# Two attentions and a quantised feed-forward on one core: projections a stretch earlier, maxima beside the group before, side work dealt out anew

### What does this kernel compute?

```python
x = x + attn_a(layernorm(x))     # 16 heads that share one 16-wide q = k: one 1024x1024 score matrix
x = x + ffn(layernorm(x))
x = x + attn_b(layernorm(x))     # 16 heads, q and k of 16 content + 32 rotary columns
x = x + ffn(layernorm(x))

def attn_b(x):                   # latents: kv_c (64), q_c (128)
    kv_c = rmsnorm(x @ W_kv) * g_kv;  q_c = x @ W_q
    q = concat(q_c @ W_qdec, rope(q_c @ W_qrope))     # "project" makes q, k of one group of 4 heads
    k = concat(kv_c @ W_kdec, rope(x @ W_krope))
    v = kv_c @ W_vdec                                 # "values"
    return softmax(causal(q @ k.T / sqrt(48))) @ v @ W_o

def ffn(x):
    h = silu(fp4(x) @ fp4(w_gate).T) * (fp4(x) @ fp4(w_up).T)      # 704 wide
    return fp4(h) @ fp4(w_down).T
```

### Which lines change?

Projected parts get a place in memory for each group (`rope_parts_d[g]`, `content_parts_d[g]`). A phase n loads the stack of group n+1 at its start and projects group n+2, whose parts wait in memory; groups 0 and 1 are projected in phase 3 of the batch before ("front"). Values become a task of their own. Group 0's maxima become X steps behind phase 3's exponentials, planned from 48.0 on, and X steps of other groups start after 10 exponentials where it was 32. The old feed-forward is dealt 6 and 2 tiles to phases 0 and 1, where it was 8 and 0; the new one 8 tiles to phase 2, where it was 3 and 5 in phases 2 and 3. In the last batch the old feed-forward is dealt 2, 3, 2 and 1 tiles to the four phases, and the batch's own last one runs in XU.

```diff
-E_ALONE, E_LAST = 32, 4
+E_ALONE, E_LAST = 10, 4
-LAST_STRETCH = 0.8
+FIRST_MAXIMA_AT = 48.0
-XU_FIRST, XV_FIRST = 3, 8
+XV_PARTS = (tuple(range(6)), (6, 7))
+XV_LAST_PARTS = ((0, 1), (2, 3, 4), (5, 6), (7,))
...
-    steps = [("M", i) for i in range(n_x if g == 0 else 0)] + [("N", 0)]
...
+    if g >= 0:
+        t = put("N", 0, t)
+        x = 0
+        for i in range(n_e):
+            t = put("E", i, t)
+            while g < 3 and x < n_x and x * (n_e - E_ALONE - E_LAST) < n_x * (i + 1 - E_ALONE):
+                t = put("X", x, t)
+                x += 1
+        for i in range(2):
+            t = put("O", i, t)
+    if g in (-1, 3) and more:
+        t = max(t, FIRST_MAXIMA_AT)
+        for i in range(n_x):
+            t = put("X", i, t)
...
-            return PS[:, u % (5 if kind == "M" else 3), :]
+            return PS[:, u % 3, :]
...
         def tasks(n, old, new):
+            if not new:
+                part = [feed_forward(XV, XV_LAST_PARTS[n], n == 0)]
+                return ([OUT_B, values_of(1), project_group(2), project_group(3, 1)] if n == 0 else
+                        [values_of(n + 1)] if n < 3 else []) + part
             if n == 0:
-                return ([OUT_B] if old else []) + [project_group(1)] + \
+                return ([OUT_B] if old else []) + [values_of(1), project_group(2)] + \
                     ([feed_forward(XV, XV_PARTS[0], True)] if old else [])
             if n == 1:
-                return ([feed_forward(XV, XV_PARTS[1], False)] if old and XV_PARTS[1] else []) + \
-                    [project_group(2)] + ([ATT_A] if new else [])
+                return ([feed_forward(XV, XV_PARTS[1], False)] if old else []) + \
+                    [values_of(2), project_group(3), ATT_A]
             if n == 2:
-                return [project_group(3)] + ([feed_forward(XU, XU_PARTS[0], True)] if new else [])
-            return [feed_forward(XU, XU_PARTS[1], False), LATENTS, project_group(0)] if new else []
+                return [values_of(3), feed_forward(XU, range(NT), True)]
+            return FRONT
+        FRONT = [LATENTS, values_of(0), project_group(0), project_group(1, 1)]
...
+            def spill(g, nth):
+                for side in range(2):
+                    sp.wait_ge(rlo_ready, 4 * nth + 2 * (side + 1))
+                    for j, part in enumerate((RHI, RLO)):
+                        sp.dma_start(rope_parts_d[g, side, j, :, :], part[side]).then_inc(spilled, 16)
+                    sp.wait_ge(lo_ready, 4 * nth + 2 * (side + 1))
+                    for j, part in enumerate((CHI, CLO)):
+                        sp.dma_start(content_parts_d[g, side, j, :, :], part[side][0:64, :]).then_inc(spilled, 16)
+                sp.wait_ge(spilled, 16 * SPILL_DMAS * (nth + 1))
+            def load_stack(g):
                 for side, dst in ((0, QS[g % 2]), (1, KS[g % 2])):
...
+            def front():
+                spill(0, 0)
+                load_stack(0)
+                spill(1, 1)
                 sp.wait_ge(stacked, 16 * STACK_DMAS)
             def group_phase(p, n, old, new, b):
-                extras()
-                if n == 1:
+                load_extras(n)
+                if n < 3:
+                    load_stack(n + 1)
+                if n == 1 and new:
...
-                if n < 3 or new:
-                    stack((n + 1) % 4)
                 sp.wait_ge(extras_in, 16 * 5)
+                if n < 3:
+                    sp.wait_ge(stacked, 16 * STACK_DMAS)
+                for task, args, _ in tasks(n, old, new) if n < 3 else ():
+                    if task == "project":
+                        spill(*args)
+                if n == 3 and new:
+                    front()
...
             def project(g, nth, t0, k, before):
...
-                    yield t0 + (1 + 1.4 * u + (2.2 if rope else 1.2)) * k
+                    yield t0 + (1.4 * u + (2.2 if rope else 1.2)) * k
+                    if u == 0 and nth:
+                        act.wait_ge(spilled, 16 * SPILL_DMAS * nth)
```

More of the change, by code:

```diff
@@ L25 @@
 HCH = ((0, 128), (128, 128), (256, 96))
-STACK_DMAS = 10
+STACK_DMAS, SPILL_DMAS = 10, 8
 EPS_LN, EPS_RMS = 1e-5, 1e-6
@@ L92, in one_after_another @@
             yield t
-T_LENGTH = {"M": 0.8, "N": 2.5, "E": 0.9, "X": 0.5, "O": 1.5}
-M_LAG, X_LAG, N_LAG, E_LAG, CAUSAL_LAG = 1.72, 1.0, 1.5, 0.6, 0.7
-E_ALONE, E_LAST = 32, 4
-STRETCH = {"out_b": 1.0, "project": 1.0, "ff": 3.87, "latents": 0.79, "att_a": 0.75}
+T_LENGTH = {"N": 2.5, "E": 0.9, "X": 0.5, "O": 1.5}
+X_LAG, N_LAG, E_LAG, CAUSAL_LAG = 1.0, 1.5, 0.6, 0.7
+E_ALONE, E_LAST = 10, 4
+STRETCH = {"out_b": 1.0, "values": 1.0, "project": 1.0, "ff": 3.87, "latents": 0.79, "att_a": 0.75}
 MOST_STRETCH = 1.2
-LAST_STRETCH = 0.8
+FIRST_MAXIMA_AT = 48.0
 GATE_AT, UP_AT, TANH_AT, HT_AT, HTC_AT = -0.75, -0.55, -0.42, 1.7, 1.8
@@ L109, with group_steps, put @@
 DOWN_LENGTH = 0.1
-XU_FIRST, XV_FIRST = 3, 8
+XV_PARTS = (tuple(range(6)), (6, 7))
+XV_LAST_PARTS = ((0, 1), (2, 3, 4), (5, 6), (7,))
 WT_START, WT_STEP = 20.0, 1.3
-def group_steps(g):
+def group_steps(g, more):
     n_e = n_x = G * NCH
-    steps = [("M", i) for i in range(n_x if g == 0 else 0)] + [("N", 0)]
[L120 to L131, removed]
+    steps, at = [], []
+    def put(kind, i, t):
+        steps.append((kind, i))
+        at.append(t)
+        return t + T_LENGTH[kind]
+    t = 0.0
+    if g >= 0:
[12 more added lines that the diff above has]
+            t = put("X", i, t)
+    return steps, at + [t]
+GROUPS = {(g, more): group_steps(g, more) for g in range(-1, 4) for more in (False, True)}
 def ff_times(tiles, first, alone):
@@ L151, in ff_times @@
     if first:
+        while len(pair) < 4:
+            pair.append(t)
+            t += 1.0
         for p in range(4):
@@ L434, in down_bank, with project_group, values_of @@
             return PS[:, 2, :] if alone else B7
[L436 to L450, removed]
+        OUT_B, LATENTS, ATT_A = ("out_b", (XV,), 10.5), ("latents", (), 24.0), ("att_a", (), 62.0)
+        def project_group(g, nth=0):
+            return ("project", (g, nth), 13.5)
+        def values_of(g):
+            return ("values", (g,), 1.0)
         def feed_forward(xb, tiles, first, alone=False):
@@ L471, in run_phase @@
                 library["begin"]()
[L472 to L475, removed]
+            stretch, more = 1.0, todo is FRONT or group in (0, 1, 2)
+            if todo is FRONT:
+                stretch = (FIRST_MAXIMA_AT - 2.0) / sum(STRETCH[task] * length for task, _, length in todo[:-1])
+            elif isinstance(group, int) and todo:
+                stretch = GROUPS[group, more][1][-1] / sum(STRETCH[task] * length for task, _, length in todo)
+                stretch = min(stretch, MOST_STRETCH)
             side, t0, before = [], 0.0, None
@@ L483, in run_phase @@
             if isinstance(group, int) and "attend" in library:
-                main = [library["attend"](group, any(n == "out_b" for n, *_ in todo))]
+                main = [library["attend"](group, *GROUPS[group, more], any(n == "out_b" for n, *_ in todo))]
             elif group == "weights" and "weights" in library:
@@ L536, in extras @@
                 for s in range(G):
                     sp.dma_start(KX[32 + 16 * s:48 + 16 * s, s, :],
-                                 CHK[16 * s:16 * s + 16, :]).then_inc(extras_in, 16)
-            def stack(g):
-                for side, dst in ((0, QS[g % 2]), (1, KS[g % 2])):
[L545 to L551, removed]
+                                 content_parts_d[g, 1, 0, 16 * s:16 * s + 16, :]).then_inc(extras_in, 16)
@@ L552, in stack @@
+            def load_stack(g):
+                for side, dst in ((0, QS[g % 2]), (1, KS[g % 2])):
                     for j, part in enumerate((0, 0, 1) if side == 0 else (0, 1, 0)):
-                        sp.dma_start(dst[32 * j:32 * j + 32, :, :], rope_parts_d[side, part, :, :]
+                        sp.dma_start(dst[32 * j:32 * j + 32, :, :], rope_parts_d[g, side, part, :, :]
                                      .rearrange("(s p) t -> p s t", p=32)).then_inc(stacked, 16)
                     for j, part in enumerate((0, 0) if side == 0 else (0, 1)):
-                        sp.dma_start(dst[96 + 16 * j:112 + 16 * j, :, :], content_parts_d[side, part, :, :]
+                        sp.dma_start(dst[96 + 16 * j:112 + 16 * j, :, :], content_parts_d[g, side, part, :, :]
@@ L573, in group_phase @@
                 sp.wait_ge(extras_in, 16 * 5)
+                if n < 3:
[5 more added lines that the diff above has]
+                    front()
+                if n == 3 and not new:
+                    sp.wait_ge(d_added, len(XV_LAST_PARTS[3]))
+                    store_y(b - 1, XV)
                 close(p)
@@ L607, in _ @@
             close(2)
-            stack(0)
+            front()
             close(3)
@@ L617, in _ @@
             close(16)
-            store_y(NB - 1)
+            store_y(NB - 1, XU)
         @block.gpsimd
```

(102 more changed lines are left out.)

51 lines of the change are left out of this document (23 added, 28 removed).

### What does the profiler show before the change?

The page is one execution under the profiler, slowest core; times in us unless marked ns, Lnnn a source line. Parts: engine busy times, 40 slices in busy tenths (PEclk is TensorE's granted clock), DMA queues, the critical chain, the costliest instruction groups (busy, mean ns, idle before and its releaser), DMA issues.

```text
span 4499.1 us, 58196 instructions
## 1 busy us (share of the span) xinstructions
PE 3524.9 (78%) x20618; PEld 1878.5 (42%) x20618; DVE 2765.2 (61%) x6542; ACT 1547.2 (34%) x3130; POOL 1747.9 (39%) x2542
## 2 busy tenths in 40 slices
PE   3668877888877887788877887778877788778876
PEld 2433434444444444344343443434444344434334
DVE  5735574865838657495656756476573865849437
ACT  1213333333333433233332333433333333324342
POOL 2521153541626335262443514444152532616216
PEclk8778988899988999899988998989988899989887
DMA  1012011121011210202102011112101121020210
GB/s 59 1 36 71 22 34 35 35 64 36 3 36 34 64 36 3 69 1 64 36 3 69 25 42 36 31 39 64 27 12 36 33 64 36 3 65 5 64 29 10
DMA packets 96906, 160.58 MB, mean 36 GB/s; under 512 B 13904, under 2 KB 33232, under 8 KB 95568
## 3 DMA queue, kind: packets, MB, share of 16 engines
q1 hardware_dynamic: 96592, 156.60, 13.9%
HBM read 81.05 MB, written 58.72 MB: 31 GB/s over the span
## 4 chain that ended last, share of the span: by engine, by line
PE 37%; DVE 25%; POOL 14%; issue 11%; ACT 6%; DMA 4%; SPq 1%; POOLq 0%; DVEq 0%; another core or an unknown queue 0%; ACTq 0%
DVE NM L1392 7%; PE PS L1098 5%; POOL HQ L732 4%; PE PS L964 3%; PE PS L789 3%; DMA BIG<-content_parts_d 3%; PE PS L855 2%; PE PS L824 2%; PE PS L1037 2%; PE PS L825 2%; POOL SC L726 2%; ACT XN L1164 2%; DVE ST L1307 2%; PE PS L1103 2%; PE PS L807 2%
## 5 line engine op out<-in xcount | busy, mean ns | idle before, releaser
L1152 ACT ACTIVATE BIG<-PS 128x512 f32<-128x512 f32 (+3 forms) x1536 | 701.1, 488 | 861.0 <-PE PS L825 857.9
L1392 DVE TENSOR_REDUCE NM<-PS 128x1 f32<-128x512 f32 (+3 forms) x1536 | 800.6, 546 | 122.3 <-PE PS L810 105.2
L807 PE MATMUL PS<-BIG 128*128 128x512 f16 (+3 forms) x1536 | 491.0, 352 | 309.1 <-DVE NM L1392 212.6
L824 PE MATMUL PS<-BIG 128*128 128x512 f16 (+3 forms) x1536 | 515.7, 343 | 109.8 <-ACT BIG L1152 50.1
L964 PE MATMUL PS<-WGU_hi,SC 128*128 128x352 f16 x2048 | 487.0, 329 | 63.7 <-DVE SC L1509 47.0
L658 POOL TENSOR_SCALAR_AFFINE_SELECT BIG<-BIG 128x512 f32<-128x512 f32 x256 | 183.0, 715 | 876.9 <-ACT BIG L1152 875.7
L825 PE MATMUL PS<-QX,KX 128*128 128x512 f16 (+3 forms) x1536 | 511.2, 340 | 0.0
L682 POOL TENSOR_TENSOR SC<-SC 128x512 f32<-128x512 f32 x128 | 162.1, 1267 | 833.7 <-DVE SC L1551 833.7
L807 PEld LDWEIGHTS PS<-BIG 128*128 128x128 f16 x1536 | 150.5, 100 | 587.6 <-DVE NM L1392 412.8
L726 POOL TENSOR_TENSOR SC<-SC 128x352 f16<-128x352 f32 x256 | 238.5, 932 | 336.2 <-DVE SC L1345 326.6
L789 PE MATMUL PS<-BIG,VB 128*32 128x512 f32 (+3 forms) x3072 | 351.5, 532 | 18.3 <-POOL BIG L658 17.4
(11 more groups left out here) (189 smaller groups left out, 6479.9 us busy)
## 6 DMA issues: line engine op xcount, KB each, us to landing
BIG<-rope_parts_d SPq DMA_DIRECT2D x192, 256.0 KB, 3.9
rope_parts_d<-SC SPq DMA_DIRECT2D x128, 256.0 KB, 2.4
BIG<-content_parts_d SPq DMA_DIRECT2D x128, 128.0 KB, 5.7
XU<-n_L_attn_a_hidden_states SPq DMA_DIRECT2D x8, 1024.0 KB, 5.8
content_parts_d<-SC SPq DMA_DIRECT2D x64, 128.0 KB, 2.5
XV<-XU SPq DMA_DIRECT2D x8, 1024.0 KB, 4.6
out_y<-XV SPq DMA_DIRECT2D x8, 1024.0 KB, 5.0
content_parts_d<-CLQ SPq DMA_DIRECT2D x32, 128.0 KB, 2.6
```

The source lines that it names most:

```text
L807: last = mm(o[:, 0:w], q[:, s, qt * P:(qt + 1) * P], kk[:, s, k0:k1], start=True, stop=not diagonal)
L824: mm(o[:, 0:q1 - q0], kk[:, s, kt * P:(kt + 1) * P], q[:, s, q0:q1], start=True, stop=False)
L1152: ac.activation(PT[:, n % 2, s, 0:q1 - q0], ring(u, kind)[:, 0:q1 - q0], ACT.Exp, scale=SCALE_B).then_inc(e_done, 1)
L1392: ve.tensor_reduce(out, o[:, 0:k1 - k0], AX.X, ALU.max, negate=True).then_inc(m_done, 1)
```

### How fast was the old version?

| | before |
|---|---|
| median of 3 runs | 4488.04 us |
| profiled execution, its own time | 4500.98 us |
| its span | 4499.1 us |
| TensorE matmul busy | 3524.9 us, 78% |
| VectorE busy | 2765.2 us, 61% |
| GpSimd busy | 1747.9 us, 39% |
| ScalarE busy | 1547.2 us, 34% |
| mean granted TensorE clock | 0.895 |
| transfers | 160.58 MB, 36 GB/s |

### What was predicted before the run?

TensorE was taken to bound the kernel on average, not everywhere. Six middle batches at 24 us less each (144 us), 80 us off the last and 16 us added to the first: 4488 - 144 - 80 + 16 = 4280 us, between 4180 and 4400.

### Did it help?

New time over old: 1.0227, so slower.

The changed kernel takes 4593.44 us (median of 4 runs, 4590.56 to 4597.52) against 4489.06 us before on the same chip: a ratio of 1.0227, 95% interval 1.0213 to 1.0242. It is slower by about 104 us, where 4280 us were forecast. The profiled execution spans 4591.4 us; before, 4499.1 us.

What follows compares the result with a forecast made beforehand.

Steps and rivals of the forecast that it cites:

- The step that failed: Head of phase 0: moving out 48 maxima (26 us of VectorE) and two feed-forward tiles leaves phase 0 at 132 us.
- the seam: Weak place between phases 3 and 0: TensorE works 15 of 26 us, then 49 of 66 us at clock 0.77.
- The second step: Middle batches: phases re-added from TensorE's busy time at 88%, giving phases 0, 1 and 2 132, 134 and 117 us.
- the two dense stretches: Denser stretches of the kernel before, said to run at 88% TensorE and a clock near 0.97.
- The third step: Phase 3: latents, projection and exponentials 85 us, spill and load 12, 48 maxima beside a projection 38; 135 us.
- The prediction's other side: Phase 3: first moved maximum stops TensorE until spilled parts return; 175 us, ending at 4540 us; slower given 0.09.
- The small terms: Last batch: 80 us off, its phase 0 falling from 183 to about 108; first batch: plus 16 us for maxima alone.

### Why was the prediction wrong?

**The main cause of the slowdown.** The 48 maxima of group 0 were moved out of a place where they cost little into one where they are paid for. With only this move undone the kernel took 4486.2 us and not 4593.4: the move costs 107 us, all of the measured loss. Leaving these maxima out saves 36 us in the kernel before (2.5 us a middle batch) and 193 us in the changed one (24 us a middle batch). Back at the head of phase 0 of the changed kernel they cost 85 us (4486.2 against 4400.7), 9 a middle batch: less than behind phase 3, but no longer next to nothing.

**The step that failed: maxima at the head of phase 0 as a load on the path.** The prediction read 66 us at the seam with 49 us of TensorE at a clock of 0.77 as a weak place, took 26 us of VectorE out of it, and let phase 0 fall from 182 to 132 us. It went from 178.7 to 154.2. With the maxima alone left out of the kernel before, phase 0 fell by 6 us; the two feed-forward tiles that left it are the likely source of most of the rest. What set the stretch was the output product and a projection, which go from hand to hand between engines, while the maxima filled their gaps. The first statistics of the feed-forward, the next task, show it. The three fences are VectorE's timeline of the kernel before, of the kernel before without these maxima, and of the changed kernel (start, length, line, what):

```profile
1362.95 0.73 DVE L1307 BATCH_NORM_STATS2 ST<-XV 128x6 f32<-128x256 f32 x2
```

```profile
1339.05 2.69 DVE L1307 BATCH_NORM_STATS2 ST<-XV 128x6 f32<-128x256 f32 x8
```

```profile
1411.33 1.39 DVE L1357 BATCH_NORM_STATS2 ST<-XV 128x6 f32<-128x256 f32 x4
```

Counted from the phase's load into QX (at 1320.2, 1295.7 and 1366.0 us) that is 42.8 us into phase 0 with the maxima, 43.3 without them, and 45.3 in the changed kernel: taking them out brought the side tasks forward by nothing. Nor did the phase wait for the exponentials: the first of them began 70.8 us into phase 0 of the kernel before, and 10.5 us without the maxima, for those 6 us. The low TensorE share and clock of this stretch were a sign that something was waited for, not of what.

**The second step: pricing a phase by TensorE's busy time at 88%.** The busy times were forecast well and the lengths were not:

| phase | busy forecast, us | busy measured | length forecast | length measured | TensorE share |
|---|---|---|---|---|---|
| 0 | 117 | 117.7 | 132 | 154.2 | 76% |
| 1 | 118 | 119.8 | 134 | 144.5 | 83% |
| 2 | 103 | 102.5 | 117 | 132.2 | 78% |
| 3 | not by this rule | 94.2 | 135 | 121.9 | 77% |

The 88% stands in no row: the two dense stretches it was read from had TensorE at work for 97.8 of 116 us and 104.8 of 120, which is 84% and 87%, and whole phases of a middle batch ran at 77 to 87% before the change. The misreading is the smaller part: at 84% phases 0 to 2 would have been forecast at 401 us and not 383, and they took 431. The batch before was also taken at 542 us, where the six middle ones took 536.3 on the mean; that is 34 of the 313 us between forecast and time.

The share was no constant. What set the length, as far as the runs show, is the side tasks in their order. The old feed-forward took 135 us for eight tiles in phase 0 (1363 to 1498, and the phase ended at 1499); now it takes 108 us for six there (to 1519.7, with the phase's end at 1520.5) and 30 us for two in phase 1 (1520.5 to 1550.5), with the other side tasks behind it in the list. The work moved and its time moved with it: phase 1 is 26 us longer and phase 0 24 us shorter. This is read from the traces; no run moved the tiles alone. The chain of waits over phase 2 after the change, by line (the row ends in the middle of a word), shows a relay and no full engine: its largest single share is "issue", time in which the profile shows nothing that the engine waited for, and GpSimd, busy 61% of that phase (80.5 of 132.2 us), holds the next places with the quantisation of the feed-forward.

```profile
by line: issue 23.1%; POOL HQ L774 16.9%; POOL SC L768 10.5%; POOL SC L755 6.2%; POOL BMHT L734 5.1%; POOL BMH L733 3.9%; POOL SC L751 3.8%; POOL BMH L736 3.6%; PE PS L1080 2.8%; POOL BIG L700 2.7%; DVE ST L1357 2.4%; POOL BMX L733 1.5%; DV
```

Removing one of the two products of each exponential step from the changed kernel took 14.6 us of TensorE busy time out of a middle batch and shortened it by 3.7 us. Before and after the change 432 and 434 us of busy time went with batches of 537 and 553 us. The Trainium skill says in "Perfetto Trace Analysis", section "Identifying the Most-Contended Engine", that matmul busy share is not a good measure of how close TensorE is to its peak, because pipelined instructions look smaller in the trace. No run here measured that distance; what this case adds is that the busy share did not give the length of a phase either.

**The third step: phase 3.** The prediction put it at 135 us and it took 122, so its terms were near (85 + 12 + 38 forecast; 70 until the projection's parts are on their way, 16 of waiting for memory, 36 of maxima and projection measured). Its being no longer than before was the trouble: the five feed-forward tiles that left it should have made it much shorter, and with the maxima back in phase 0 it is 98.6 us. So the 38 us of maxima beside a projection were sized well (36 came) and 23 of them were pure loss, at the end of a phase that had only that projection left to run beside them.

The prediction's other side, that the first moved maximum stops TensorE until the parts return and that nothing fills the phase, happened in its mechanism: TensorE's records leave a hole of 8.0 us ahead of the first maximum, inside a stretch of 16 us at 8 us of work. It priced phase 3 too high at 175 us, where 122 came, and its 4540 us had the sign right. No run divides the 23 us that a phase 3 pays between that wait and the maxima themselves, but the stores of the second projection tell how they add up. Counted from the phase's start, its two sides leave for memory at 95.0 and 109.8 us, where they leave at 83.7 and 93.8 with the maxima back in phase 0. So some 11 us are lost up to the first, the hole of 8 us among them, and 5 more up to the second. From there the phase lasts another 12 us and not 5, and VectorE spends 11 of them on the last reductions alone.

**The small terms.** In the last batch 80 us were forecast and 38 came, since its phase 0 with four side tasks and two tiles takes 136.0 us where 108 were forecast, and its phase 3 with the closing stage grew by 8 us. The first batch with the stages ahead of it lost 31 us where 16 were forecast (46 ahead of the first phase 0, 15 back in the batch). With the maxima at the head of phase 0 all the rest of the change together is worth 0.22% (0.9978): phases 0 and 1 together 11.5 us longer (296.7 to 308.2), phases 2 and 3 together 8.9 us shorter (239.9 to 231.0), and the last batch makes the gain (496.0 to 463.8 us). With these maxima left out of both kernels the rest of the change is worth more, 59 us (4460.1 to 4400.7).

### What carries over to other kernels?

Before work is moved "beside" something else, ask what the stretch it leaves is waiting for: take the work out of the old kernel and time it. Here one such run (the kernel before without these maxima took 4460 us, 36 us less) would have told that there was little to win. Time it in the new place too: the same maxima at the head of the same phase cost 36 us before the rest of the change and 85 us after it. When phases run a serial list of side tasks, add up the list, task by task from their first and last records, and not an engine's busy time at a share. Here filler work was cheapest beside the longest relay of small tasks, and dearest in a phase that had lost its side tasks.

### What did the runs show of the hardware?

When one of the two products of each exponential step was left out of the changed kernel, 48 of some 735 recorded products of phase 0 and of 761 in phase 2, the granted clock fell from 0.94 to 0.86 in phase 2 and from 0.89 to 0.84 in phase 0, a mean over stretches at its two levels, 1.2 and 2.4 GHz. TensorE's busy time fell by 14.6 us a batch, where 66 us of records went; the lower clock is one likely reason and the overlap of the records another, and they were not separated. The Trainium skill says in "TensorE: Matmul & The Clock Gate", section "Part 1: The HAM clock gate", that the throttled clock is the default and activity releases it; the lower clock after work was taken out agrees.

The loads of the stacked parts landed in 5.9 us (256 KB) and 7.4 us (128 KB) in the median where they took 3.9 and 5.7 us before; now ten of them are issued in one run, where it was five and, after another wait, five. That this is the reason was not tested.
